# Fewer weight sums at the end of V's first products, and a chunk-by-chunk layout of the feed-forward activations in DRAM

### What does this kernel compute?

```python
xn = _layernorm(x)
x = x + _L0_attn_ref(xn, Wq, Wk, Wv, Wo, gamma, beta) + _L0_ffn_ref(xn, gate_w, down_w, ...)

def _L0_attn_ref(hidden_states, ...):        # 16 heads of 128, 4096 tokens
    q = _feature_map(q, gamma, beta) * D ** (-0.5)
    k = _feature_map(k, gamma, beta)
    attn = where(mask, einsum('bqhd,bkhd->bhqk', q, k) ** 2, 0.0)
    o = einsum('bhqk,bkhd->bqhd', attn, v) / (sum(attn) + EPS)
    return o.reshape(b, t, H * D) @ Wo.T

def weight_quant(w):
    scale = 1.0 / clip(mean(abs(w)), 1e-05, None)
    return clip(round(w * scale), -1, 1) / scale

def bit_linear(x, w, g):
    xq = activation_quant(rms_norm(x, g))    # 8 bits, scale from the row's largest value
    return xq @ weight_quant(w).T

def _L0_ffn_ref(x, gate_w, down_w, ...):     # 2048 -> 2 x 5632 -> 2048
    gate, up = split(bit_linear(x, gate_w, gate_norm_w), 2)
    return bit_linear(gate * sigmoid(gate) * up, down_w, down_norm_w)
```

### What was edited?

From the 32nd tile on, the table `ABS_1` no longer has a sum on ScalarE behind every product of V but behind every second one, as before that tile. So 78 sums are ScalarE's, 78 to 175 are VectorE's, and by the unchanged rule of `ABS_V` (seven a head) the six that moved come into the fourteenth head. The buffer in DRAM for the activations changes its shape: a chunk was 128 rows of 2 KB, 22 KB apart; now it is 256 KB in a row. Sizes, order and waits of the stores and loads are as before.

```diff
-    hgscr = dtmp("hgscr", [NOWN, 128, INTER], F32)
+    hgscr = dtmp("hgscr", [NPAIR * NOWN, 128, 512], F32)
...
-            if tile >= 4 and (vs % 2 == 0 or tile == NT - 1):
+            if tile >= 4 and vs % 2 == 0:
                 ABS_1[i] = len(ABS_1)
     N_1 = len(ABS_1)
     ABS_1B = {c: N_1 + c - c // 4 for c in range(64) if c % 4 < 3}
...
         def store_h(it):
-            g, s = divmod(it, NOWN)
             sp.wait_ge(dve.h, at["hg", it])
             at["hgw", it] = s_hgw[it % 4].did(sp.dma_start(
-                out=hgscr[s][:, g * 512:(g + 1) * 512], in_=hgb[it % 4][:]), 16)
+                out=hgscr[it], in_=hgb[it % 4][:]), 16)
...
         def load_h(c):
-            jc, s = divmod(c, NOWN)
             if c >= 6:
                 sp.wait_ge(dve.h, at["hq", c - 6])
             at["hgr", c] = s_hgr[c % 6].did(sp.dma_start(
-                out=hgr[c % 6][:], in_=hgscr[s][:, jc * 512:(jc + 1) * 512]), 16)
+                out=hgr[c % 6][:], in_=hgscr[c]), 16)
```

### Where does the old version spend its time?

How to read it: one execution, slowest core, us unless ns; L and a number is a source line. 1 busy time by engine, 2 the same in 40 slices (tenths; PEclk the granted TensorE clock), 3 DMA queues, 4 the chain that set the end, 5 groups by cost and what they waited for, 6 DMA issues and landing times.

```text
span 2512.7 us, 50697 instructions; the slowest of 8 cores (2494.7 to 2512.7 us)
## 1 busy us (share of the span) xinstructions
PE 2391.4 (95%) x13908; PEld 1205.1 (48%) x14180; DVE 1576.9 (63%) x2229; ACT 1254.9 (50%) x2215; POOL 435.9 (17%) x780
## 2 busy tenths in 40 slices
PE   5999889999999999999999699999999998899999
PEld 2555344445555555555555344444444444444444
DVE  4766035557777777777765677676767635665554
ACT  1444344445555555555555366576666544543332
POOL 0000000003333333333332211111111100011110
PEclk8999999999999999999999899999999999999999
DMA  8876876754444444444422788998887778768764
GB/s 206 258 243 215 207 226 199 239 181 130 127 136 128 137 134 133 132 130 133 125 60 73 247 286 273 304 305 266 268 264 258 214 233 218 218 224 249 210 203 149
DMA packets 182085, 498.82 MB, mean 199 GB/s; under 512 B 18880, under 2 KB 60224, under 8 KB 175936
## 3 DMA queue, kind: packets, MB, share of 16 engines
q1 hardware_dynamic: 114816, 289.75, 36.2%
q0 software_dynamic: 38016, 144.72, 20.6%
q10 hardware_dynamic: 28992, 61.09, 7.6%
HBM read 451.18 MB, written 61.08 MB: 204 GB/s over the span
## 4 chain that ended last, share of the span: by engine, by line
PE 82%; DMA 8%; DVE 4%; ACT 3%; issue 2%; ACTq 0%; POOL 0%; DVEq 0%; SPq 0%; POOLq 0%
PE j_ps L740 16%; PE v_ps L710 14%; PE d_ps L906 12%; PE ups L825 10%; PE gps L825 10%; PE o_ps L787 5%; PE s_ps L765 5%; PE j_ps L743 4%; DMA wfp<-gwt_r 4%; PE wops L881 3%; DMA wfx<-dwt_r 2%; DMA hgr<-hgscr 1%; DMA xf<-xfull 1%; PE tp_ps L682 1%; ACT s L1426 1%
## 5 line engine op out<-in xcount | busy, mean ns | idle before, releaser
L1426 ACT ACTIVATE s<-s_ps,rk 128x512 bf16<-128x512 f32 (+3 forms) x768 | 442.7, 581 | 313.5 <-PE s_ps L765 287.9
L740 PE MATMUL j_ps<-xnT,wkf 128*128 128x512 bf16 x1946 | 536.8, 379 | 9.0 <-ACT rk L1420 1.7
L710 PE MATMUL v_ps<-wvb,xnT 128*128 128x512 bf16 x1996 | 455.2, 385 | 29.1 <-ACT vst L1344 11.5
L634 POOL TENSOR_TENSOR s<-s,maskb 128x128 bf16<-128x128 bf16 x512 | 294.6, 580 | 836.7 <-ACT s L1426 835.5
L825 PE MATMUL gps<-terng,xqT 128*128 128x512 bf16 x1378 | 320.4, 382 | 25.4 <-DVE terng L1168 12.6
L710 PEld LDWEIGHTS v_ps<-wvb,xnT 128*128 128x128 bf16 x2048 | 200.8, 99 | 267.5 <-issue 42.5
L825 PE MATMUL ups<-ternu,xqT 128*128 128x512 bf16 x1381 | 319.1, 381 | 1.5
L906 PE MATMUL d_ps<-dtern,hqT 128*128 128x512 bf16 x1380 | 302.6, 379 | 3.7 <-DVE hqT L1286 2.2
L740 PEld LDWEIGHTS j_ps<-xnT,wkf 128*128 128x128 bf16 x2048 | 194.3, 98 | 147.1 <-issue 5.9
L787 PE MATMUL o_ps<-vt,s 128*128 128x129 bf16 x2304 | 253.5, 220 | 3.0 <-POOL s L634 0.9
L787 PEld LDWEIGHTS o_ps<-vt,s 128*128 128x128 bf16 x2304 | 181.6, 98 | 144.7 <-issue 13.5
(11 more groups left out here) (129 smaller groups left out, 2633.7 us busy)
## 6 DMA issues: line engine op xcount, KB each, us to landing
wfp<-gwt_r POOLq DMA_DIRECT2D x156, 512.0 KB, 6.4
wfp<-gwt_r SPq DMA_DIRECT2D x112, 512.0 KB, 4.5
wfx<-dwt_r SPq DMA_DIRECT2D x88, 512.0 KB, 5.9
wfp<-dwt_r POOLq DMA_DIRECT2D x88, 512.0 KB, 5.7
wfp<-gwt_r ACTq DMA_DIRECT2D x84, 512.0 KB, 5.3
xf<-xfull SPq DMA_DIRECT2D x32, 1024.0 KB, 6.5
hgscr<-hgb SPq DMA_DIRECT2D x88, 256.0 KB, 5.6
hgr<-hgscr SPq DMA_DIRECT2D x88, 256.0 KB, 3.9
```

The lines of the kernel that those rows point to most:

```text
L634: at["mask", u] = pool.did(po.tensor_tensor(s2[u % NS2][:, 0:128], s2[u % NS2][:, 0:128], maskb[:, slot * 128:(slot + 1) * 128], ALU.mult))
L710: ins = te.matmul(v_ps[i % 4][:], xv[:, j, f, s * 128:(s + 1) * 128], wvb[m % 2][:, f * 512:(f + 1) * 512], start=(f == 0), stop=(f == 15))
L740: ins = te.matmul(j_ps[c % 2][:], wkf[h % 2][:, f * 128:(f + 1) * 128], xv[:, j, f, :], start=(f == 0), stop=(f == 15))
L1426: at["s_read", x] = did(sc.activation(s2[u % NS2][:, 0:w], s_ps[x % 3][:, 0:w], ACT.Square, scale=rk[:, c + slot:c + slot + 1]))
```

### What were the times without the change?

| | |
|---|---|
| three timed runs | median 2573.23 us (2514.45 to 2799.8) |
| the profiled execution, its own time | 2514.22 us |
| its span, slowest of 8 cores (core 2) | 2512.7 us (the cores: 2494.7 to 2512.7) |
| TensorE busy | 2391.4 us, 95% of the span |
| VectorE, ScalarE, GpSimd busy | 1576.9, 1254.9, 435.9 us |
| the chain that ended last | TensorE 82%, DMA 8%, VectorE 4%, ScalarE 3% |
| a sum on ScalarE | 1.06 us and 0.19 us to read the sum, 84 of them |
| a sum on VectorE | 1.22 us, 92 of them |
| stores and loads of the activations | 88 and 88, 256 KB each, median 5.6 and 3.9 us from issue to landing |
| their waits, in the stage of Wo | ScalarE 44.4 us in 28 waits |

### What was predicted before the run?

It took TensorE as the bound where the change acts (95% of the span busy), so only its idle time counted: 2514 - 6 (sums) + 1 (VectorE) - 1 (layout) = 2508 us, range 2482 to 2555 us.

### What happened to the run time?

About level: a run takes 0.38% less time than it did.

The kernel got faster by about 0.4%: ratio of the time after to the time before 0.9962, 95% interval 0.9947 to 0.9977. It took 2502.82 to 2507.59 us, against 2511.05 to 2521.32 us before in the same comparison, 9.6 us less in the mean. These are six of twelve executions of each kernel; in the others, whatever the kernel, cores of a die ran long at a lower granted clock, and the median over all twelve, 2573.22 us, is theirs. The profiled execution took 2507.33 us.

What follows compares the result with a forecast made beforehand.

Steps and rivals of the forecast that it cites:

- I take back 6 of the 11.5 us: End of the first part: of TensorE's 11.5 us wait for ScalarE to empty its banks, 6 us go away.
- With one sum for two products the loads have twice the time to land: End of the first part: halving ScalarE's sums per product doubles loading time; ScalarE had waited 28.1 us for the sums' weights.
- The second load of V's weights keeps some of the idle time: End of the first part: this large load comes in the same place, so only 6 of 11.5 us are regained.
- VectorE's six more sums cost 0 to 1 us: Fourteenth head of attention: six sums of 1.22 us, 7.3 us on a partly idle VectorE, add 0 to 1 us.
- The layout gives 0 to 3 us: Stores and loads of the activation chunks: one-piece DRAM rows gain 0 to 3 us; stores were already hidden behind products.
- The two stalls of the stage of Wo: Activation loads' 15.92 and 15.77 us waits, read as behind Wo's 4 MB fetch, not shortened; if both vanished, about 2476 us.
- The rival, 44 us lost to crowded DRAM: Stage of Wo: neighbouring rows crowd DRAM, 88 loads each 0.5 us longer, 44 us, giving 2558 us; no separate chance given.

### Why was the prediction right in place and direction, had half of the mechanism, and was too small in its size?

**The main cause.** The gain comes from fewer sums on ScalarE, hence fewer chunk loads and more time for each. At the end of the first part, 8 MB of V's weights (float32 in DRAM) are fetched in two loads of 4 MB, while ScalarE sums weight chunks that it loads itself (512 KB each) into two buffers. A chunk whose load meets a load of V's weights is late; ScalarE stands before it, does not empty TensorE's four banks meanwhile, and TensorE runs out of banks. Before, a sum behind each product left two products of time for a load; the change leaves four and takes 3 MB away. Before, GpSimd issued the two loads of V's weights on core 2 at 264.10 and 300.46 us:

```profile
264.10 2.12 POOL L608 DMA_DIRECT2D wvb<-wv_r  x4 [245.54 <-PE v_ps L710]
300.46 2.12 POOL L608 DMA_DIRECT2D wvb<-wv_r  x4 [34.24 <-PE v_ps L710]
```

The chain of core 2 before shows the chunk loads that ScalarE stood before (start, length, what):

```profile
270.58 17.56 DMA wfp<-gwt_r
...
304.46 14.40 DMA wfp<-gwt_r
```

They took 17.56 and 14.40 us, where the median load of these chunks lands after 5.3 us. ScalarE's waits for such loads between 250 and 345 us fell from 40.3 to 24.6 us on that core, and TensorE's waits for ScalarE from 11.5 to 3.5 us. The stretch from the last transposed tile to the first quantised tile's transpose shrank from 88.5 to 81.7 us in the mean of the cores and from 92.8 to 81.9 us on the core that was slowest before. With the sums changed alone the ratio was 0.9967 (0.9956 to 0.9978), as with the whole change (0.9962); with the layout alone it was 0.9999 (0.9985 to 1.0014).

The Trainium skill, in "DMA: Bandwidth & Descriptors", section "Queues, rings and completion order", says that each DMA engine goes round between the queues that have work, a packet at a time. The trace of core 2 before agrees: between 271 and 281 us the queue of V's weights (q0) and ScalarE's (q10) sent equally many packets, 314 and 310 (queue, packets, MB, share):

```profile
q0 software_dynamic: 314, 1.15, 78.0%
q10 hardware_dynamic: 310, 0.68, 24.4%
```

So the chunk is not late for its own size alone. In ScalarE's queue a store of V's products (520 KB, `vsc<-vst`) was issued before it:

```profile
267.23 0.38 ACTq L1350 DMA_DIRECT2D vsc<-vst  x1
...
270.58 0.33 ACTq L1355 DMA_DIRECT2D wfp<-gwt_r  x1
```

The store took 19.7 us to land, until 286.9 us, and the chunk landed behind it, at 288.1 us. The load of 14.40 us had no store before it, but another late chunk. After the change both late loads of core 2 stand behind such a store. No run took the store away, so what it costs is not shown.

**"I take back 6 of the 11.5 us" that TensorE waits for ScalarE: right in kind, too small in size.** This is the step that failed. The prediction took the 6 us as a share of the slowest core's wait for ScalarE, and no row gave the share. That core's wait fell by 8.0 us (11.5 to 3.5), and its stretch by 10.9 us. Of the other 2.9 us, 2.0 are a second wait behind the same late ScalarE, which the prediction did not count: the first quantised tile's transpose waited 2.4 us for VectorE before and 0.4 us after, and VectorE's work on that tile begins behind ScalarE's part of it, which started at 331.45 us before and at 320.51 us after. The last 0.9 us is not settled; TensorE's clock can be in it. In the slice from 280 to 300 us of before, core 2's TensorE was busy 13.29 us at a granted clock of 0.83, a mean between its two levels of 1.2 and 2.4 GHz, and right behind the wait of 6.5 us the clock was 0.50, the lower level:

```profile
280.00:300.00 20.00, 13.29 (x53) 5.57 (x53) 0.00 (x0) 6.74 (x12) 0.00 (x0) 0.83 0.75 208
...
290.00:295.00 5.00, 4.01 (x10) 1.52 (x12) 0.00 (x0) 2.41 (x5) 0.00 (x0) 0.50 0.80 214
```

The matmuls of the stretch took 379 ns in the median and up to 634 ns. But such slow matmuls are there after the change too: nine of core 2 took over 400 ns in each of the two traces. With no sum at all behind the last twelve products, V's products waited 0.2 us for ScalarE on core 2, and none of its matmuls took more than 379 ns:

```profile
L707 PE MATMUL v_ps<-wvb,xnT x275: 376/379/379, 279.7 to 344.9; 128*128 128x512 bf16 x138
```

The Trainium skill, in "TensorE: Matmul & The Clock Gate", section "What's actually happening", has TensorE fall to 1.2 GHz when it has been idle, and the rows of core 2 agree: the slow matmuls are there with the stall and gone without it. Not every stall brings them: on core 4 before, the stretch held 4.6 us of such waits, none longer than 1.5 us, and no matmul over 379 ns.

**"With one sum for two products the loads have twice the time to land": half of the cause.** With a third buffer and all traffic kept, the stretch fell from 88.5 to 84.4 us; with ScalarE's work and buffers kept and 2.8 MB of its loads taken away, to 84.0 us; with the sums moved but their bytes still fetched in the same place, to 87.6 us, which is no clear difference, and the ratio was 1.0005 (0.9994 to 1.0015). The prediction named only the time to land, and not that half of the loads, and their 3 MB, go away where V's weights are fetched. The fewer bytes do not help by bringing V's weights earlier, since TensorE waited for these nowhere in the stretch; they help by making ScalarE's own loads less late.

**"The second load of V's weights keeps some of the idle time": right.** TensorE still waits 3.1 us for ScalarE in the mean of the cores, and with no sums there the stretch shrinks further, from 81.7 to 78.9 us: 76.0 us for its 22 products and 2.6 us of idle time.

**"VectorE's six more sums cost 0 to 1 us": nothing that shows in attention, where they are made.** Attention took 829.3 us, against 831.4 us before. Even eight sums a head gave 830.5 us. But later stages got longer, as the sum below shows, and for these the prediction had no term.

**"The layout gives 0 to 3 us": right, it gives nothing.** The two stalls of the stage of Wo, 15.92 and 15.77 us before, were 16.39 and 16.19 us after. As the prediction read them, they begin where 4 MB of Wo's weights are fetched (GpSimd issued these loads on core 2 at 2083.11 and 2126.31 us, the stalls began at 2083.47 and 2127.20 us), and a chunk in one piece waits as long. The rival, 44 us lost to crowded DRAM, did not come: the loads landed after 3.9 us, as before.

**The sum.** 2508 us from a base of 2514 is a ratio of 0.9976; measured was 0.9962 (0.9947 to 0.9977), 9.6 us and not 6. That it came this near is in part luck, for two misses of opposite sign meet in it. In the mean of the cores the stretch gained 6.8 us and attention 2.1 us, and later stages gave some 6 us back: from the last output product of attention to the first with Wo (gate and up) 617.1 us instead of 613.9, the product with Wo 152.4 instead of 150.7, the end of attention 62.8 instead of 61.8, the quantised tiles 177.5 instead of 177.1 us. In the four kernels with fewer sums on ScalarE, gate and up took 616.1 to 617.1 us, in the four others 613.9 to 614.8 us, so this part goes with the moved sums. It is idle time of TensorE: 11.3 us instead of 8.2 us in the mean of the cores, of which 9.6 instead of 7.6 us were spent waiting for VectorE's ternary weights and 1.4 instead of 0.3 us for ScalarE's silu. Why these waits grow is open. No run isolated it.

### What carries over to other kernels?

An engine that both empties PSUM banks and waits for its own loads passes every late load on to TensorE as soon as the banks are full. Look in the chain for the small load that meets a large one, and at what was issued before it in its own queue. Then take such loads out of that place or issue them earlier; here fewer bytes alone gave 4.5 us, an earlier issue alone 4.1 us, and half as many sums, which does both, 6.8 us. Price such a stall by the whole stretch on the slowest core, not by one wait alone: a second wait stood behind the same late engine, 2.0 us beside the 8.0.

### What did the runs show that was not expected?

- Attention has a time of its own to 0.1 us, but it differs between programs whose attention code is the same: 831.2 us on nearly every core in the kernels with ScalarE's 84 sums, 829.3 us with 78, and 832.4 to 833.9 us with 78 sums and six idle loads ahead of it. The difference sits in single heads: the third, seventh and eleventh took 54.8 us before and 54.3 us after, while the others between them took 54.1 to 54.4 us in both. Three times in attention the chain of core 2 before goes through 1.34 us of a mask operation on GpSimd, whose median is 0.43 us. What lengthens it there was not tried, so the 2.1 us that attention gained come with the change but are not shown to be caused by the sums.
- 256 KB in a row in DRAM, instead of 128 rows of 2 KB that lie 22 KB apart, changed neither stores (5.6 us) nor loads (4.1 and 3.9 us), nor the time (0.9999).
